# Block-diagonal keys of an attention: GpSimd multiplies replaced by small DMAs, with new queue orders

## What was changed

Groups 0 and 1 (`KEARLY = 2`) get their masked keys from VectorE, four multiplies with the head mask each. From group 2 on SyncE issues sixteen DMAs per group, one for each head, that copy the head's 8 rows of keys into its column block (four pieces of 64 floats in each row); the zeros beside them stay from groups 0 and 1. GpSimd no longer makes any. The scores of such a group wait for all sixteen DMAs. The fixed orders of all engines, and the turns of the PSUM banks, are new throughout; the diff shows where they begin and the whole stretch in which GpSimd's and SyncE's masked keys stand.

```diff
--- before.py
+++ after.py
-KDVE = 0
+KEARLY = 2
...
 PE_ORDER = """
-    F_ctx.0 W_qkv.0 F_k.0 F_v.0 F_T.0 W_sq.0 F_q.0 S0.0 F_ctx.1 F_k.1 F_ctx.2 S1.0 T0.0 F_k.2 T1.0 V0.0 F_T.1 V1.0
...
+    F_ctx.0 W_qkv.0 F_k.0 F_ctx.1 F_T.0 F_q.0 S0.0 F_v.0 W_sq.0 W_small.0 F_T.1 T0.0 F_ctx.2 S1.0 F_k.1 V0.0 T1.0
+    F_k.2 V1.0 F_q.1 O0.0 T2.0 Y0.0 F_T.2 S0.1 T3.0 F_q.2 V2.0 V3.0 F_v.1 T0.1 S1.1 O1.0 F_ctx.3 T1.1 Y1.0 F_k.3
...
 ACT_ORDER = """
-    F_ctx.0 W_qkv.0 F_k.0 F_n.0 F_v.0 F_T.0 F_q.0 F_n.1 F_ctx.1 F_k.1 S0.0 W_sq.0 F_ctx.2 S1.0 T0.0 F_k.2 T1.0 F_T.1
...
+    F_ctx.0 W_qkv.0 F_n.0 F_k.0 F_ctx.1 F_T.0 F_q.0 F_n.1 F_v.0 S0.0 F_T.1 F_n.2 F_ctx.2 T0.0 S1.0 W_sq.0 F_k.1 T1.0
...
 DVE_ORDER = """
-    F_ln.0 F_ln.1 F_ag.0 F_m.0 F_ln.2 F_ln.3 F_ln.4 F_ag.1 F_m.1 M0.0 M1.0 S0.0 S1.0 F_ag.2 M2.0 M3.0 S2.0 S3.0
...
+    F_ln.0 F_ag.0 F_ln.1 F_m.0 F_ln.2 F_ag.1 F_ln.3 F_ln.4 K0.0 W_gate.0 K1.0 F_m.1 K2.0 F_ag.2 K3.0 M0.0 S0.0 M1.0
+    S1.0 F_ln.5 M2.0 M3.0 S2.0 S3.0 K0.1 R0.0 O0.0 K1.1 W_mix.0 Y0.0 K2.1 M0.1 M1.1 S0.1 S1.1 K3.1 R1.0 O1.0 F_ln.6
...
 POOL_ORDER = """
-    W_const.0 F_r.0 K0.0 A_x.0 K1.0 F_r.1 K2.0 K3.0 A_x.1 K0.1 K1.1 K2.1 K3.1 K0.2 A0.0 A1.0 A2.0 A3.0 A4.0 K1.2
-    A5.0 A6.0 A7.0 K2.2 K3.2 B_r.0 A_x.2 F_r.2 K0.3 A_x.3 K1.3 K2.3 K3.3 A_x.4 F_r.3 B_r.1 K0.4 K1.4 B_r.2 A_x.5
-    A_x.6 K2.4 K3.4 K0.5 K1.5 K2.5 K3.5 I0.0 I1.0 I2.0 I3.0 I0.1 I1.1 I2.1 I3.1 I0.2 I1.2 K0.6 K1.6 I2.2 I3.2 K2.6
-    K3.6 B_r.3 B_r.4 K0.7 K1.7 K2.7 B_r.5 A_x.7 K3.7 I0.3 I1.3 I2.3 I3.3 I0.4 I1.4 I2.4 I3.4 I0.5 I1.5 I2.5 I3.5
...
+    F_r.0 F_r.1 A_x.0 W_const.0 A0.0 A1.0 A2.0 A3.0 A_x.1 F_r.2 A4.0 A_x.2 A5.0 A6.0 A7.0 B_r.0 A_x.3 F_r.3 A_x.4
+    A_x.5 B_r.1 B_r.2 I0.0 I1.0 I2.0 I3.0 I0.1 B_r.3 I1.1 I2.1 I3.1 I0.2 I1.2 I2.2 I3.2 B_r.4 B_r.5 I0.3 I1.3 A_x.6
+    I2.3 I3.3 I0.4 I1.4 I2.4 I3.4 A_x.7 I0.5 I1.5 I2.5 I3.5 B_r.6 J0.0 J1.0 B_r.7 J2.0 J3.0 J0.1 J1.1 J2.1 J3.1 I0.6
...
 SP_ORDER = """
-    F_ctx.0 W_bo.0 W_gate.0 F_x.0 F_ctx.1 F_x.1 F_x.2 F_x.3 F_x.4 W_sq.0 F_x.5 F_ctx.2 F_ctx.3 F_ctx.4 W_w1.0 F_x.6
-    F_x.7 W0.0 F_ctx.5 F_ctx.6 W1.0 F_ctx.7 L0.0 L1.0 L2.0 P0.0 L3.0 L4.0 P1.0 P2.0 P3.0 P4.0 P5.0 P6.0 P7.0 P8.0
...
+    F_ctx.0 F_x.0 W_gate.0 F_x.1 F_x.2 F_ctx.1 F_x.3 F_x.4 F_x.5 W_sq.0 W_bo.0 F_ctx.2 F_ctx.3 W_w1.0 F_x.6 F_ctx.4
+    F_x.7 K0.2 K1.2 K2.2 F_ctx.5 F_ctx.6 F_ctx.7 K3.2 K0.3 K1.3 K2.3 K3.3 K0.4 K1.4 K2.4 K3.4 W0.0 W1.0 K0.5 K1.5
+    K2.5 K3.5 K0.6 K1.6 K2.6 K3.6 L0.0 L1.0 L2.0 K0.7 K1.7 K2.7 K3.7 P0.0 P1.0 L3.0 P2.0 P3.0 P4.0 P5.0 L4.0 P6.0
+    P7.0 P8.0 P9.0 P10.0 P11.0 P12.0 P13.0 P14.0 P15.0 P16.0 P17.0 P18.0 L0.1 L1.1 L2.1 P0.1 L3.1 P1.1 L4.1 P2.1
...
+        kbd_in = [sem("kbd_in0"), sem("kbd_in1")]
...
+                if name == "K":
+                    sp.wait_ge(kk_sb, at(i, 1, 1))
+
+                    wait(sp, s_ps, at(i - 1, UNITS, 0))
+                    for head in range(4 * n, 4 * n + 4):
+                        r, h = divmod(head, HPR)
+                        rows = slice(HALF * r + HD * h, HALF * r + HD * h + HD)
+                        sp.dma_start(kbd[rows, i % 2, :, h, :], kk[rows, i, 0, :].rearrange("p (n s) -> p n s", s=SEQ)
+                                     ).then_inc(kbd_in[i % 2], 16)
...
-                if name == "K":
-                    pool.wait_ge(kk_sb, at(i, 1, 1))
-
-                    wait(pool, s_ps, at(i - 1, UNITS, 0))
-                    pool.tensor_tensor(kbd[:, i % 2, n, :, :], spread(kk[:, i, 0, bass.ts(n, SEQ)].unsqueeze(1), 1, HPR),
-                                       headmask[:, :, :], ALU.mult).then_inc(kbd_last, 1)
...
-                    first = min(KDVE, 2 * n + 2)
-                    wait(pe, kbd_sb, at(i, KDVE, first) if first else 0)
-                    wait(pe, kbd_last, at(i, BPG - KDVE, 2 * n + 2 - first) if first < 2 * n + 2 else 0)
+                    if i < KEARLY:
+                        pe.wait_ge(kbd_sb, at(i, BPG, 2 * n + 2))
+                    else:
+                        pe.wait_ge(kbd_in[i % 2], 16 * HEADS * ((i - KEARLY) // 2 + 1))
```

More of the change, by code:

```diff
@@ L86 @@
-    C_k.2 C_y.3 G0.6 C_r.2 H0.6 C_p.4 C_y.4 G1.6 C_v.2 C_x4.3 H1.6 C_k.3 G0.7 C_T.5 C_r.3 H0.7 C_s.5 G1.7 H1.7 C_T.6
-    C_x4.4 C_v.3 C_p.5 C_s.6 C_y.5 C_T.7 C_k.4 C_s.7 C_p.6 C_y.6 C_r.4 C_x4.5 C_p.7 C_y.7 C_k.5 C_v.4 C_x4.6 C_r.5
+    F_ctx.0 W_qkv.0 F_k.0 F_ctx.1 F_T.0 F_q.0 S0.0 F_v.0 W_sq.0 W_small.0 F_T.1 T0.0 F_ctx.2 S1.0 F_k.1 V0.0 T1.0
+    F_k.2 V1.0 F_q.1 O0.0 T2.0 Y0.0 F_T.2 S0.1 T3.0 F_q.2 V2.0 V3.0 F_v.1 T0.1 S1.1 O1.0 F_ctx.3 T1.1 Y1.0 F_k.3
+    V0.1 V1.1 S0.2 O0.1 T2.1 F_T.3 W0.0 Y0.1 T3.1 W1.0 V2.1 V3.1 W2.0 F_v.2 O1.1 S1.2 Y1.1 T0.2 F_ctx.4 B_T.0 W3.0
@@ new lines @@
+    T1.2 B_gate.0 F_k.4 V0.2 V1.2 F_q.3 T2.2 O0.2 S0.3 Y0.2 T3.2 F_T.4 W4.0 V2.2 V3.2 F_v.3 O1.2 W5.0 Y1.2 S1.3
+    B_T.1 F_ctx.5 T0.3 B_gate.1 F_k.5 B_T.2 T1.3 B_gate.2 F_q.4 V0.3 V1.3 S0.4 O0.3 T2.3 Y0.3 F_T.5 B_pos.0 F_q.5
+    T3.3 W6.0 F_T.6 S1.4 V2.3 V3.3 F_q.6 T0.4 O1.3 F_T.7 W7.0 Y1.3 T1.4 F_v.4 T2.4 S0.5 F_ctx.6 V0.4 V1.4 F_k.6 T3.4
+    O0.4 Y0.4 S1.5 V2.4 V3.4 F_q.7 T0.5 O1.4 F_v.5 Y1.4 T1.5 B_T.3 B_gate.3 F_ctx.7 V0.5 V1.5 T2.5 S0.6 O0.5 T3.5
+    Y0.5 F_k.7 V2.5 V3.5 N0.0 S1.6 O1.5 T0.6 Y1.5 N1.0 E0.0 B_T.4 E1.0 B_gate.4 T1.6 F_v.6 B_T.5 E2.0 N2.0 B_gate.5
@@ new lines @@
+    E3.0 S0.7 E4.0 B_pos.1 E5.0 T2.6 E6.0 E7.0 V0.6 V1.6 E8.0 E9.0 T3.6 N3.0 O0.6 E10.0 Y0.6 S1.7 V2.6 V3.6 E11.0
+    T0.7 F_v.7 T1.7 E12.0 O1.6 N4.0 E13.0 Y1.6 T2.7 E14.0 V0.7 V1.7 E15.0 E16.0 O0.7 E17.0 T3.7 Y0.7 E18.0 V2.7 V3.7
+    O1.7 Y1.7 B_T.6 B_gate.6 N0.1 E0.1 B_T.7 E1.1 B_gate.7 G0.0 N1.1 E2.1 H0.0 B_pos.2 E3.1 E4.1 G1.0 N2.1 E5.1 H1.0
+    E6.1 E7.1 N3.1 E8.1 E9.1 G0.1 N4.1 E10.1 E11.1 H0.1 E12.1 E13.1 E14.1 G1.1 E15.1 E16.1 C_T.0 E17.1 H1.1 C_s.0
+    E18.1 N0.2 E0.2 C_p.0 E1.2 C_y.0 N1.2 G0.2 E2.2 E3.2 H0.2 C_T.1 N2.2 G1.2 E4.2 E5.2 C_s.1 N3.2 H1.2 E6.2 G0.3
@@ L88 @@
+    E7.2 C_x4.0 H0.3 E8.2 C_k.0 E9.2 C_r.0 G1.3 E10.2 H1.3 C_p.1 E11.2 C_v.0 E12.2 G0.4 C_T.2 E13.2 E14.2 C_s.2 H0.4
+    G1.4 C_y.1 H1.4 C_p.2 C_T.3 G0.5 C_s.3 H0.5 C_y.2 G1.5 C_x4.1 H1.5 C_k.1 C_T.4 G0.6 C_p.3 C_s.4 C_r.1 C_y.3 H0.6
+    C_v.1 G1.6 C_p.4 C_x4.2 C_y.4 H1.6 C_T.5 C_k.2 G0.7 C_s.5 C_x4.3 H0.7 C_r.2 C_k.3 G1.7 C_p.5 C_v.2 H1.7 C_r.3
+    C_T.6 C_y.5 C_x4.4 C_s.6 C_k.4 C_T.7 C_v.3 C_p.6 C_s.7 C_x4.5 C_y.6 C_k.5 C_p.7 C_r.4 C_y.7 C_r.5 C_v.4 C_x4.6
     C_k.6 C_v.5 C_x4.7 C_r.6 C_k.7 C_v.6 C_r.7 C_v.7
@@ L106 @@
-    C_T.5 J1.7 C_n.6 C_sq.3 C_kr.3 G1.7 D_n.4 C_p.5 C_T.6 C_out.2 C_pT.5 C_x4.4 C_n.7 C_p.6 C_T.7 C_k.4 C_sq.4
-    C_pT.6 D_n.5 C_p.7 C_kr.4 C_pT.7 C_x4.5 C_out.3 D_n.6 C_k.5 C_sq.5 C_x4.6 C_kr.5 D_n.7 C_k.6 C_out.4 C_x4.7
+    F_ctx.0 W_qkv.0 F_n.0 F_k.0 F_ctx.1 F_T.0 F_q.0 F_n.1 F_v.0 S0.0 F_T.1 F_n.2 F_ctx.2 T0.0 S1.0 W_sq.0 F_k.1 T1.0
+    F_k.2 S2.0 O0.0 F_q.1 T2.0 S3.0 F_T.2 W_small.0 T3.0 F_q.2 S0.1 F_v.1 T0.1 S1.1 O1.0 F_ctx.3 F_n.3 T1.1 F_k.3
+    S2.1 S3.1 O0.1 T2.1 F_T.3 W0.0 T3.1 B_n.0 S0.2 W1.0 S1.2 O1.1 F_v.2 W2.0 T0.2 B_T.0 F_ctx.4 W3.0 T1.2 F_k.4 S2.2
@@ new lines @@
+    S3.2 F_q.3 T2.2 O0.2 F_n.4 B_n.1 T3.2 F_T.4 S0.3 W4.0 F_n.5 O1.2 F_v.3 S1.3 B_T.1 F_ctx.5 T0.3 B_n.2 F_k.5 B_T.2
+    W5.0 T1.3 F_q.4 S2.3 S3.3 O0.3 T2.3 F_T.5 F_n.6 F_q.5 S0.4 T3.3 F_T.6 W6.0 F_n.7 S1.4 F_q.6 O1.3 T0.4 B_gate.0
+    F_T.7 S2.4 T1.4 F_v.4 F_ctx.6 T2.4 S3.4 F_k.6 O0.4 W7.0 T3.4 B_n.3 S0.5 S1.5 F_q.7 O1.4 T0.5 F_v.5 B_T.3 T1.5
+    S2.5 S3.5 T2.5 O0.5 F_ctx.7 T3.5 F_k.7 S0.6 N0.0 S1.6 O1.5 T0.6 N1.0 B_n.4 B_T.4 U0.0 U1.0 B_n.5 B_T.5 S2.6 U2.0
+    S3.6 T1.6 F_v.6 U3.0 U4.0 U5.0 U6.0 N2.0 U7.0 T2.6 U8.0 B_gate.1 T3.6 O0.6 S0.7 N3.0 U9.0 U10.0 S1.7 T0.7 U11.0
@@ new lines @@
+    T1.7 S2.7 O1.6 U12.0 U13.0 F_v.7 S3.7 N4.0 U14.0 T2.7 U15.0 U16.0 O0.7 U17.0 T3.7 U18.0 O1.7 B_n.6 B_T.6 N0.1
+    B_n.7 J0.0 B_T.7 U0.1 U1.1 G0.0 N1.1 J1.0 U2.1 U3.1 U4.1 G1.0 N2.1 U5.1 J0.1 B_gate.2 U6.1 J1.1 N3.1 U7.1 U8.1
+    U9.1 G0.1 U10.1 U11.1 N4.1 U12.1 U13.1 U14.1 U15.1 G1.1 C_n.0 C_T.0 U16.1 U17.1 U18.1 N0.2 C_p.0 J0.2 C_pT.0
+    U0.2 U1.2 J1.2 G0.2 N1.2 C_n.1 U2.2 U3.2 N2.2 C_T.1 G1.2 J0.3 U4.2 U5.2 D_n.0 G0.3 U6.2 C_p.1 U7.2 C_x4.0 U8.2
+    J1.3 C_k.0 N3.2 U9.2 J0.4 C_sq.0 G1.3 C_kr.0 U10.2 C_pT.1 C_n.2 U11.2 U12.2 J1.4 G0.4 U13.2 C_T.2 U14.2 J0.5
@@ L108 @@
+    C_n.3 C_out.0 G1.4 C_p.2 C_pT.2 C_T.3 J1.5 G0.5 D_n.1 G1.5 C_x4.1 C_n.4 J0.6 C_p.3 C_T.4 C_k.1 C_pT.3 C_sq.1
+    G0.6 J1.6 C_kr.1 C_p.4 D_n.2 G1.6 C_pT.4 C_n.5 C_x4.2 J0.7 C_T.5 D_n.3 G0.7 C_k.2 C_sq.2 C_x4.3 J1.7 C_p.5
+    C_kr.2 G1.7 C_k.3 C_pT.5 C_n.6 D_n.4 C_T.6 C_kr.3 C_x4.4 C_n.7 C_sq.3 C_T.7 C_p.6 D_n.5 C_pT.6 C_out.1 C_k.4
+    C_x4.5 C_p.7 C_out.2 C_pT.7 C_k.5 C_kr.4 C_sq.4 D_n.6 C_out.3 C_sq.5 C_x4.6 C_kr.5 D_n.7 C_k.6 C_x4.7 C_out.4
     C_sq.6 C_out.5 C_kr.6 C_k.7 C_sq.7 C_kr.7 C_out.6 C_out.7
@@ L131 @@
-    C_rd.4 C_y.4 C_m.5 D_ln.4 J0.7 H1.6 C_ln.6 C_ag.6 C_v.2 D_ag.4 C_m.6 J1.7 H0.7 D_m.4 C_s.5 C_u.2 C_max.5 C_nb.5
-    H1.7 C_ln.7 C_ag.7 C_v.3 C_rd.5 C_s.6 C_m.7 C_max.6 C_nb.6 C_y.5 D_ln.5 D_ag.5 D_m.5 C_s.7 C_max.7 C_rd.6 C_nb.7
-    C_y.6 D_ln.6 D_ag.6 C_rd.7 C_u.3 D_m.6 C_y.7 D_ln.7 D_ag.7 C_v.4 C_u.4 D_m.7 C_v.5 C_u.5 C_v.6 C_u.6 C_v.7 C_u.7
```

(2 more changed lines are left out.)

53 lines of the change are left out of this document (37 added, 16 removed).

## The computation

```python
x = x + _L0_xattn_ref(_layernorm(x, axis=-1), ctx_1024, L0_xattn_Wq, L0_xattn_Wk, L0_xattn_Wv, L0_xattn_Wo, L0_xattn_bo)
x = x + _L0_ffn_ref(_layernorm(x, axis=-1), L0_ffn_Wg, L0_ffn_W1, L0_ffn_b1, L0_ffn_Wo, L0_ffn_bo)   # top 2 of 8 experts
x = x + _L1_xattn_ref(ctx_1024, _layernorm(x, axis=-1), L1_xattn_Wq)                                # one head, causal
x = x + _L1_ffn_ref(_layernorm(x, axis=-1), L1_ffn_W_r, L1_ffn_W_k, L1_ffn_W_v, L1_ffn_mu_r, L1_ffn_mu_k)

# in _L0_xattn_ref
q = (x @ Wq.T).reshape(b, t, h, s)
k_ = (context @ Wk.T).reshape(b, tc, h, s)
v = (context @ Wv.T).reshape(b, tc, h, s)
dot = jnp.einsum('bthd,bchd->bhtc', q * inv4, k_ * inv4)
attn = jax.nn.softmax(dot, axis=-1)
out = jnp.einsum('bhtc,bchd->bthd', attn, v).reshape(b, t, e)
return out @ Wo.T + bo
```

## Where the time went without the edit

| what | us |
|---|---|
| time, median of 3 runs (243.13 to 246.42) | 244.86 |
| the profiled execution's own time | 245.36 |
| its span in the profile | 243.3 |
| PE (TensorE) busy | 203.9 (84%) |
| DVE (VectorE) busy | 170.5 (70%) |
| ACT (ScalarE) busy | 157.3 (65%) |
| POOL (GpSimd) busy | 141.7 (58%) |
| POOL, masked keys (line 536), 32 times | 40.1 |

### Profiler output for the unedited kernel

One profiled execution on the slowest core, in us unless ns is written; L12 is line 12 of the kernel. 1 busy time (PEld: TensorE's weight loads), 2 busy tenths in 40 slices (PEclk: granted clock), 3 DMA queues, 4 the chain that ended last, 5 costly groups with the idle time before them and its releaser, 6 DMA issues.

```text
span 243.3 us, 5935 instructions
## 1 busy us (share of the span) xinstructions
PE 203.9 (84%) x1734; PEld 142.0 (58%) x1734; DVE 170.5 (70%) x616; ACT 157.3 (65%) x421; POOL 141.7 (58%) x165
## 2 busy tenths in 40 slices
...
GB/s 153 215 291 249 298 29 1 4 3 0 4 0 22 58 35 114 41 76 124 110 138 142 194 78 108 219 162 153 133 174 211 139 104 112 122 65 22 7 58 47
DMA packets 31630, 25.63 MB, mean 105 GB/s; under 512 B 3016, under 2 KB 29040, under 8 KB 31600
## 3 DMA queue, kind: packets, MB, share of 16 engines
...
...
## 4 chain that ended last, share of the span: by engine, by line
PE 46%; issue 15%; DVE 14%; DMA 11%; POOL 6%; ACT 6%; ACTq 1%; DVEq 0%; POOLq 0%; SPq 0%
DMA gg<-gs_slots,dest 9%; PE ps L1175 7%; PE ps L1155 6%; PE ps L1164 5%; POOL gg L558 4%; PE ps L1072 2%; PE ps L1234 2%; PE ps L1117 2%; DVE ssub L809 2%; PE ps L1301 2%; PE ps L1185 2%; PE ps L1217 2%; PE ps L1118 2%; PE ps L1236 2%; PE ps L1235 2%
## 5 line engine op out<-in xcount | busy, mean ns | idle before, releaser
L536 POOL TENSOR_TENSOR kbd<-kk,headmask 128x512 f32<-128x512 f32 x32 | 40.1, 1276 | 10.2 <-ACT kk L611 9.0
L558 POOL DMA_INDIRECT gg<-gs_slots,dest x32 | 31.1, 972 | 22.4 <-DMA gs_slots<-w_nat 8.2
L547 POOL DMA_INDIRECT xs_slots<-xnB,dest x32 | 31.3, 979 | 20.8 <-DVE dest L954 11.9
L1234 PE MATMUL ps<-w,xsT 128*128 x53 | 21.0, 396 | 11.9 <-DVE w_nat L978 6.3
L667 ACT ACTIVATE th<-ps 128x256 f32<-128x256 f32 x53 | 19.9, 381 | 14.5 <-PE ps L1236 12.5
L803 DVE TENSOR_REDUCE mx<-ps 128x8 f32<-128x512 f32 x32 | 21.5, 682 | 9.2 <-PE ps L1155 9.2
L978 DVE SCALAR_TENSOR_TENSOR w_nat<-th,ps 128x256 f32<-128x256 f32 x53 | 21.5, 413 | 7.3 <-ACT th L667 6.8
L638 ACT ACTIVATE pT<-ps 128x512 f32<-128x512 f32 x32 | 19.0, 595 | 7.2 <-PE ps L1164 6.1
L1175 PEld LDWEIGHTS ps<-vx,pT 128*64 128x64 f32 x512 | 17.0, 138 | 8.9 <-issue 4.3
L809 DVE TENSOR_TENSOR ssub<-ps,mx 128x512 f32<-128x512 f32 x32 | 21.3, 680 | 0.3 <-issue 0.2
L1164 PE MATMUL ps<-ident,prob 128*128 128x128 f32 x128 | 20.6, 286 | 0.8 <-ACT pT L638 0.7
...
## 6 DMA issues: line engine op xcount, KB each, us to landing
...
xs_slots<-xnB,dest POOLq DMA_INDIRECT x32, 2.3
```

Of the source, the lines that this page charges most:

```text
L536: pool.tensor_tensor(kbd[:, i % 2, n, :, :], spread(kk[:, i, 0, bass.ts(n, SEQ)].unsqueeze(1), 1, HPR), headmask[:, :, :], ALU.mult).then_ ...
L547: pool.indirect_dma_start(xs_dram[c % XREG][:, :], bass.IndirectOffsetOnAxis(ap=dest[:, c, k, u:u + 1], axis=0), xn["B"][:, i % XSBUF, t, ...
L558: pool.indirect_dma_start(gg[:, t % 2, k, :], None, gs_dram[c][:, :], bass.IndirectOffsetOnAxis(ap=dest[:, c, k, u:u + 1], axis=0)).then_i ...
L1234: pe.matmul(o, xsT[:, u % 2, 0, b, :], hi, start=True, stop=False)
```

## Forecast, written ahead of the run

One chain was taken to set the time up to the first scores, with TensorE nearly full from 40 us. From 244.9 us, 1.8 for the start and 2 for the freed GpSimd came off: 241.1, predicted 241 us, range 236 to 247.

## Timing with the edit

Slower: a run takes 6.1% more time than it did.

The changed kernel takes 260.02 us (median of 4 runs, 258.01 to 260.46) against 244.75 us before. The ratio is 1.061, with a 95% interval of 1.052 to 1.070: it is slower by 6%.

What follows compares the result with a forecast made beforehand.

Steps and rivals of the forecast that it cites:

- The small DMAs cost about 0.43 us each: SyncE's queue: sixteen DMAs at about 0.43 us, 7 us per group, 41 us in all, fit into some 13 us of attention.
- TensorE never waits for the masked keys: GpSimd's masked keys: 40.1 us of work removed, TensorE never waiting for them, so all but 2 us is slack.
- The slot clears stand behind masked keys in the queue: SyncE's in-order queue: slot clears and first slot loads stand behind masked keys; the last group's keys come at 102 us.
- The start gives 3.8 us: Chain to first scores: values' copy moves behind them, 3.8 us leave, 1.8 kept; freed GpSimd gives 2 towards the experts.
- The strongest way to the other side: SyncE's queue: near 1 us per DMA, 16 us a group, late from group 4, about 251 us; slower given 0.12.

## Afterwards

### Why the prediction was wrong

**Main cause.** The forecast was 241 us, range 236 to 247, and 260.0 us were measured. The sixteen small DMAs that replace GpSimd's multiplies are issued by SyncE one after the other, 0.73 us apart, and a group's scores wait for the last of them. The last one begins 11.1 us after the first and lands 1.9 us later, so that 13.3 us lie between keys and scores, where the kernel before had 4.9 us for group 6. TensorE waited 14.6 us for keys. With four of the sixteen issued and the same orders (twelve heads then keep old keys) the time fell from 260.0 to 238.3 us; with twice as many issues of half the size it rose to 328.8 us; with the sixteen spread over two queues no wait for keys was left (at 289.3 us, for a new cost on ScalarE).

- **The small DMAs cost about 0.43 us each, 7 us per group, and fit into a group's 13 us of attention.** This step failed, twice. The price was taken from a DMA of another shape (128 partitions, from DRAM); the new one (8 partitions, four pieces, SBUF to SBUF) measured 0.69 us and 0.73 from start to start, 11.8 us a group. And the test was the wrong one. It compared the queue's work with the length of a group, which is throughput, and indeed a queue with 11.8 us of work in 13 us just keeps up. What counts is how long after the keys the scores are due. With only four copies issued, so that no scores waited for keys, the new orders left 10.2 us for groups 6 and 7. At the price assumed the path would be about 9.2 us and would just fit: an estimate from fifteen starts 0.47 us apart, as the plain loads stand, 1.89 us for the last to land and 0.25 us to the matmul. At 0.73 us it is 13.3 us and doesn't fit, and the waits of these groups were 2.93 and 3.04 us. By that estimate the size of this one term decided the sign.
- **TensorE never waits for the masked keys, so their removal from GpSimd is mostly slack.** The observation held for the kernel before. The step missed that the replacement had a new, longer path for the same data. An operation without a wait says nothing about a substitute that needs 13.3 us where the scores came 4.9 us after the keys.
- **The slot clears stand behind masked keys in the queue.** The prediction had this in its worst case alone, and only for the clears: it missed that keys also stand behind the clears. The queue was full with the keys of the earlier groups until 65.6 us, then came the two zero fills, and after them two issues were held 4.49 and 1.35 us, so group 5's scores waited 7.30 us. The first scatter, too, now waited for the late fills, until 77.25 us. With the fills issued ahead of all keys the time was 251.8 us: their place accounts for 8.2 us, and the kernel is slower than before (about 245.5 us beside that run) without them too.
- **The start gives 3.8 us, of which 1.8 are kept, and the freed GpSimd gives 2.** The direction was right. The scores started 2.75 us sooner (14.70 against 17.45), not 3.8: the transpose of the next group's context had been put ahead of the query's path, 1.1 us. With four of the sixteen DMAs the kernel was 5.7 us faster than the one before (238.3 against 244.0), so orders and freed engine together are worth somewhat more than the 3.8 us forecast, with most of the keys' copying left out. The split wasn't shown: that run's first scores of group 7 were only 0.9 us ahead of the kernel before, so most of its gain arises behind the attention's scores, and no run separates the freed GpSimd from the orders.
- **The strongest way to the other side: near 1 us an issue, late scores and late slot loads, 251 us.** It was the right mechanism with too low a chance: 0.73 us was enough, and the time was 260 us. Most of the distance is the keys behind the fills, which it didn't name (251.8 us without). Two more things are in the trace. The delays follow one another: the fixed order of TensorE puts the next group's keys behind this group's scores, so that groups 6 and 7 each put their own 13.3 us path on the chain. And behind the waits the granted clock was 0.50 (1.2 GHz): eight score matmuls took 1.98 us there and 1.09 us at 1.00. The same 1734 matmuls kept TensorE busy 208.2 us, and 201.9 us in the run with four DMAs, where no scores waited for keys.

The new orders didn't cause the loss. With the old ones and the same DMAs the kernel took 266.3 us.

Left open: why the 8-partition copy costs 0.69 us to issue and the 128-partition load 0.43. Whether fewer issues with the same bytes would win, such as one DMA for two heads, has no measurement: the one variant of that kind gave no result. Nor does a run show the new orders with the masked keys on GpSimd at good places in its list; with them at the places that were tried the time was 257.0 us, and that run had delays of its own on GpSimd and VectorE.
